# Mixing matmuls of a fused convolution and LoRA layer split into two row tiles of 64 rows, with the parts added afterwards by ScalarE and VectorE

## The diff under test

Each slot becomes a matmul of its own on 64 of the array's rows: slot 0 on partitions 0 to 63, slot 1 on 64 to 127, each with its own PSUM bank. The 64x64 block of a slot lies with its low part beside its high part (`blk_w`: 64 zero columns, high, low), so that one matmul by z_hi makes 128 output rows: rows 0 to 63 of the bank from the high part, rows 64 to 127 from the low part. The second matmul, by z_lo, takes the zero columns and the high part, and adds its product to rows 64 to 127. A third, of 36 rows, takes the LoRA part, sums and biases. A half-tile thus has six matmuls of 64 or 36 rows in place of four of 128 or 104. Its result lies in two halves of two banks: ScalarE copies them into y (four copies of 64x512, two in the first and last pair), and VectorE adds two y's to x (in the first and last pair two direct additions of 64x512 and one of y). y has one place for each of the two additions. Banks rotate between `out_ps`, `t_ps` with `spare_ps`, and in the last tile the product groups. The orders of the engines' bodies are moved accordingly; the fills of b_sel and t_parts get other rows.

```diff
+GROUPS = 2
 SLOT_ROWS = GROUPS * RANK
-NCASE = NLORA + 1
-MISC = GROUPS * SR
-SUM_ROWS = GROUPS
-BIAS = MISC + SLOTS * SUM_ROWS
-UP_ROWS = BIAS + 2
-TM_ROWS = BIAS - MISC
-UP_DMAS = SLOTS * 2 + 1
+SUM_ROWS = 2
+CASE_ROWS = SLOT_ROWS + SUM_ROWS
+UP_ROWS = CASE_ROWS + 2
+MISC = CHAN + SLOT_ROWS
+UP_FIRST = SLOTS * 3
+UP_DMAS = SLOTS * 2
...
-        blk_f = sb("blk_f", [P, 2, P])
-        blk_place = slab("blk_slab", 2 * 2 * P * 4)
-        blk_hi = at("blk_hi", [P, 2, P], blk_place, F32R)
-        blk_lo = at("blk_lo", [P, 2, P], blk_place + 2 * P * 4, F32R)
+        blk_f = sb("blk_f", [P, 2, CHAN])
+        blk_place = slab("blk_slab", (UP_W + BIAS_W) * 4)
+        blk_w = at("blk_w", [P, 2, BLK_W], blk_place, F32R)
         up_hi = at("up_hi", [P, UP_W + BIAS_W], blk_place, F32R)
-        up_lo = sb("up_lo", [P, UP_W + BIAS_W], F32R)
+        y_place = slab("y_slab", 2 * HALF * 4)
+        y = at("y", [P, 2, HALF], y_place)
...
+        group_banks = [[group[:, n, :] for n in range(SLOTS)] for group in (group_x, group_a)]
+        out_banks = [ps_h[:] for ps_h in out_ps]
+        tile_banks = [ps_i[:] for ps_i in tile_ps]
...
+        SLOT = [slice(n * CHAN, (n + 1) * CHAN) for n in range(SLOTS)]
+        def is_direct(q):
+            return is_pair(q, 0) or is_pair(q, LAST)
+        def copied_by(q, i, h, n):
+            if is_pair(q, 0):
+                return 2 * (2 * i + h) + n
+            if is_pair(q, LAST):
+                return 8 + (LAST - 1) * 16 + 2 * (2 * i + h) + n
+            return q * 16 + (4 * (2 * i + h) + n - 8)
+        def first_by(q, i, h):
+            return q * 4 + (2 * i + h + 1 - 4)
+        def direct_by(q, i, h):
+            return (0 if is_pair(q, 0) else 8) + 2 * (2 * i + h + 1)
+        def banks_of(q, i, h):
+            if is_pair(q, LAST) and i == 1:
+                return group_banks[h]
+            if h == 1 and (i == 0 or is_pair(q, 0)):
+                return tile_banks
+            return out_banks
...
             def blk_high(q, i):
                 if is_pair(q, 0):
-                    act.wait_ge(blk_first, 2 * SLOTS)
+                    act.wait_ge(blk_first, 2)
                 else:
                     act.wait_ge(half_done, half_by(q - 1, i, 1))
-                    act.wait_ge(blk_in[i], q * 16 * SLOTS)
-                act.activation(blk_hi[:, i, :], blk_f[:, i, :], ACT.Copy).then_inc(blk_hi_ready, 1)
+                    act.wait_ge(blk_in[i], q * 16)
+                act.activation(blk_w[:, i, CHAN:2 * CHAN], blk_f[:, i, :], ACT.Copy).then_inc(blk_hi_ready, 1)
             def t_high(q, i):
                 act.wait_ge(t_mixed, tile_by(q, i))
-                act.activation(t_parts[0:MISC, i, :], tile_ps[i][0:MISC, 0:P], ACT.Copy).then_inc(t_hi_ready, 1)
+                if is_pair(q, 0):
+                    act.wait_ge(ones_made, 2)
+                for n in range(SLOTS):
+                    rows = slice(n * CHAN, n * CHAN + SLOT_ROWS)
+                    act.activation(t_parts[rows, i, 0:CHAN], tile_ps[i][rows, 0:CHAN], ACT.Copy).then_inc(t_hi_ready, 1)
+            def copy_parts(q, i, h):
+                banks = banks_of(q, i, h)
+                act.wait_ge(half_done, half_by(q, i, h))
+                if is_direct(q):
+                    if not (is_pair(q, 0) and i == 0 and h == 0):
+                        act.wait_ge(half_added, half_by(q, i, h) - 1)
+                    else:
+                        act.wait_ge(b_red_ready, 1)
+                        act.wait_ge(ws_out, 16 * SUM_ROWS)
+                elif is_pair(q, 1) and i == 0 and h == 0:
+                    act.wait_ge(half_added, half_by(q, i, h) - 1)
+                else:
+                    act.wait_ge(first_added, first_by(q, i, h) - 1)
+                act.activation(y[SLOT[0], 1, :], banks[0][SLOT[1], :], ACT.Copy).then_inc(half_copied, 1)
+                act.activation(y[SLOT[1], 1, :], banks[1][SLOT[0], :], ACT.Copy).then_inc(half_copied, 1)
+                if is_direct(q):
+                    return
+                act.wait_ge(half_added, half_by(q, i, h) - 1)
+                for n in range(SLOTS):
+                    act.activation(y[SLOT[n], 0, :], banks[n][SLOT[n], :], ACT.Copy).then_inc(half_copied, 1)
...
                 z21_high(q - 1)
-                if not is_pair(q, PLAIN_PAIRS):
-                    left_high(q, "A22", (q - 1, "P4"))
+                copy_parts(q - 2, 1, 1)
+                left_high(q, "A22", (q - 1, "P4"))
                 z22_high(q - 1)
                 blk_high(q - 1, 1)
-                if not is_pair(q, PLAIN_PAIRS):
-                    copy_p1(q)
-                    for i in (1, 0):
-                        t_high(q - 1, i)
+                copy_p1(q)
+                for i in (1, 0):
+                    t_high(q - 1, i)
                 left_high(q, "S1", (q, "P1"))
                 left_high(q, "S4", (q, "P2"))
+                copy_parts(q - 1, 0, 0)
                 z11_high(q)
+                copy_parts(q - 1, 0, 1)
                 if more:
                     left_high(q + 1, "S3", (q, "P7"))
+                    copy_parts(q - 1, 1, 0)
                     left_high(q + 1, "A11", (q, "P5"))
                     blk_high(q, 0)
                     left_high(q + 1, "A12", (q, "P3"))
                     left_high(q + 1, "S2", (q, "P6"))
                 else:
                     blk_high(q, 0)
+                    copy_parts(q - 1, 1, 0)
                     z22_high(q)
+                    copy_parts(q - 1, 1, 1)
                     blk_high(q, 1)
                     t_high(q, 1)
                     z12_high(q)
                     t_high(q, 0)
-                    act.wait_ge(half_done, half_by(q - 1, 1, 1))
                     for n in range(NPART):
                         z21_high_last(n)
+                    for i in range(2):
+                        for h in range(NH):
+                            copy_parts(q, i, h)
...
             def blk_low(q, i):
                 dve.wait_ge(blk_hi_ready, blk_by(q, i))
-                dve.tensor_tensor(blk_lo[:, i, :], blk_f[:, i, :], blk_hi[:, i, :].bitcast(F32), ALU.subtract).then_inc(blk_lo_ready, 1)
+                dve.tensor_tensor(blk_w[:, i, 2 * CHAN:], blk_f[:, i, :], blk_w[:, i, CHAN:2 * CHAN].bitcast(F32), ALU.subtract).then_inc(blk_lo_ready, 1)
             def t_low(q, i):
-                dve.wait_ge(t_hi_ready, tile_by(q, i))
-                ranks = t_parts[0:MISC, i, :]
-                dve.scalar_tensor_tensor(out=ranks, in0=ranks.bitcast(F32), scalar=const["low_rows"][0:MISC, 0:1],
-                                         in1=tile_ps[i][0:MISC, 0:P], op0=ALU.mult, op1=ALU.add).then_inc(t_lo_ready, 1)
+                for n in range(SLOTS):
+                    rows = slice(n * CHAN, n * CHAN + RANK)
+                    dve.wait_ge(t_hi_ready, (tile_by(q, i) - 1) * SLOTS + n + 1)
+                    dve.tensor_tensor(t_parts[rows, i, CHAN:], tile_ps[i][rows, 0:CHAN], t_parts[rows, i, 0:CHAN].bitcast(F32),
+                                      ALU.subtract).then_inc(t_lo_ready, 1)
...
-            def add_x(q, i, h, result=None):
+            def add_x(q, i, h):
+                if is_direct(q):
+                    banks = banks_of(q, i, h)
+                    dve.wait_ge(x_in[i], (q + 1) * 16)
+                    dve.wait_ge(half_done, half_by(q, i, h))
+                    for n in range(SLOTS):
+                        dve.tensor_tensor(xo[SLOT[n], i, HALVES[h]], banks[n][SLOT[n], :], xo[SLOT[n], i, HALVES[h]],
+                                          ALU.add).then_inc(direct_added, 1)
+                    dve.wait_ge(half_copied, copied_by(q, i, h, 2))
+                    dve.wait_ge(direct_added, direct_by(q, i, h))
+                    dve.tensor_tensor(xo[:, i, HALVES[h]], y[:, 1, :], xo[:, i, HALVES[h]], ALU.add).then_inc(half_added, 1)
+                    return
                 dve.wait_ge(x_in[i], (q + 1) * 16)
-                dve.wait_ge(half_done, half_by(q, i, h))
-                dve.tensor_tensor(xo[:, i, HALVES[h]], out_ps[h][:] if result is None else result, xo[:, i, HALVES[h]],
-                                  ALU.add).then_inc(half_added, 1)
+                dve.wait_ge(half_copied, copied_by(q, i, h, 2))
+                dve.tensor_tensor(xo[:, i, HALVES[h]], y[:, 1, :], xo[:, i, HALVES[h]], ALU.add).then_inc(first_added, 1)
+                dve.wait_ge(half_copied, copied_by(q, i, h, 4))
+                dve.wait_ge(first_added, first_by(q, i, h))
+                dve.tensor_tensor(xo[:, i, HALVES[h]], y[:, 0, :], xo[:, i, HALVES[h]], ALU.add).then_inc(half_added, 1)
...
                 z_low(q - 1, "21", u[:, 2, :, :])
                 left_low(q, "A22")
                 z_low(q - 1, "22", c22_raw[:])
+                add_x(q - 2, 1, 1)
                 blk_low(q - 1, 1)
                 for i in (1, 0):
                     t_low(q - 1, i)
                 left_low(q, "S1")
                 make_c11(q)
```

(157 more changed lines are left out.)

117 lines of the change are left out of this document (72 added, 45 removed).

## The program it belongs to

```python
x = x + ffn(cond(x, cond_128), ...)        # x: 64 batches, 64 channels, 1024 values

def cond(x, embedding, ...):               # a mixed 1x1 convolution for each batch
    h = gelu(embedding @ W0 + b0, approximate=False)
    h = gelu(h @ W1 + b1, approximate=False)
    att = softmax((h @ W2 + b2) / 1.0)
    agg_w = einsum('bk,koi->boi', att, weight[..., 0])     # 64x64 for each batch
    agg_b = att @ bias_k
    return einsum('boi,bih->boh', agg_w, x) + agg_b[:, :, None]

def ffn(x, weight, bias, lora_A, lora_B, starts):          # 1024 to 1024, LoRA of rank 16
    y = einsum('bsd,od->bso', x, weight) + bias
    seg = searchsorted(starts, arange(64), side='right') - 1
    adapter = clip(seg - 1, 0, 2)
    lo = einsum('bsr,bor->bso', einsum('bsd,brd->bsr', x, lora_A[adapter]), lora_B[adapter])
    return y + where(seg > 0, lo, 0)
```

## The kernel as it stood

| | |
|---|---|
| median of three runs | 426.22 us (426.03 to 426.25) |
| the profiled execution's own time, and its span | 426.37 us, 424.5 us |
| busy in the span: PE, DVE, ACT | 420.1, 318.9, 159.8 us (99%, 75%, 38%) |
| granted TensorE clock, mean | 0.999 |
| P1 of three consecutive pairs begins | 124.56, 149.51, 174.46 us |
| DMA | 76.69 MB, mean 181 GB/s |
| chain that ended last | PE 99% |

### Profiler output for the unedited kernel

One profiled execution on the slowest core, in us unless ns is written; L12 is line 12 of the kernel. 1 busy time (PEld: TensorE's weight loads), 2 busy tenths in 40 slices (PEclk: granted clock), 3 DMA queues, 4 the chain that ended last, 5 costly groups with the idle time before them and its releaser, 6 DMA issues.

```text
span 424.5 us, 9786 instructions
## 1 busy us (share of the span) xinstructions
PE 420.1 (99%) x3176; PEld 406.0 (96%) x3176; DVE 318.9 (75%) x607; ACT 159.8 (38%) x305; POOL 4.0 (1%) x16
## 2 busy tenths in 40 slices
PE   9999999999999999999999999999999999999996
PEld 9999998999999999999999999999999999999995
DVE  3698967987776868767696776869677685967666
ACT  4778883342331414233141422414132241413311
POOL 2001000000000000000000000000000000000000
PEclk9999999999999999999999999999999999999999
DMA  7997846848464363845536374563637546364455
GB/s 259 315 307 170 294 138 220 269 141 240 145 186 147 118 206 108 238 144 173 160 110 196 125 239 143 160 173 109 188 134 221 160 137 187 111 191 138 145 177 203
DMA packets 37504, 76.69 MB, mean 181 GB/s; under 512 B 14808, under 2 KB 17020, under 8 KB 37488
## 3 DMA queue, kind: packets, MB, share of 16 engines
q1 hardware_dynamic: 37200, 75.93, 57.8%
q10 hardware_dynamic: 288, 0.55, 0.4%
HBM read 57.69 MB, written 18.77 MB: 180 GB/s over the span
## 4 chain that ended last, share of the span: by engine, by line
PE 99%; DVE 0%; issue 0%; DVEq 0%
PE group_a L1267 39%; PE group_x L1267 29%; PE out_ps L1306 10%; PE group_x L1240 6%; PE group_a L1240 6%; PE out_ps L1313 3%; PE spare_ps L1211 2%; PE t_ps L1285 1%; PE spare_ps L1285 1%; PE spare_ps L1330 0%; PE out_ps L1330 0%; PE group_x L1306 0%; DVE xo L976 0%; PE group_x L1313 0%; PE t_ps L1319 0%; PE out_ps L1365 0%
## 5 line engine op out<-in xcount | busy, mean ns | idle before, releaser
L1267 PE MATMUL group_a<-wa_hi,xs 128*128 128x268 f32 x896 | 175.7, 287 | 0.0
L1267 PEld LDWEIGHTS group_a<-wa_hi,xs 128*128 128x128 f32 x896 | 143.4, 188 | 1.8
L1267 PE MATMUL group_x<-wa_hi,xs 128*128 128x268 f32 x672 | 132.4, 287 | 0.0
L1267 PE MATMUL group_a<-wa_lo,xs 128*128 128x268 f32 x448 | 128.2, 286 | 0.0
L1267 PEld LDWEIGHTS group_x<-wa_hi,xs 128*128 128x128 f32 x672 | 107.5, 188 | 0.7
L648 ACT ACTIVATE xs<-raw 128x512 fp32r<-128x512 f32 x84 | 52.5, 626 | 121.9 <-PE group_x L1267 80.9
L1267 PE MATMUL group_x<-wa_lo,xs 128*128 128x268 f32 x336 | 96.2, 286 | 0.0
L1267 PEld LDWEIGHTS group_a<-wa_lo,xs 128*128 128x128 f32 x448 | 84.5, 189 | 1.7
L656 ACT ACTIVATE z_hi<-u 128x536 fp32r<-128x536 f32 x44 | 28.6, 653 | 94.7 <-PE out_ps L1313 83.0
L1267 PEld LDWEIGHTS group_x<-wa_lo,xs 128*128 128x128 f32 x336 | 63.3, 188 | 0.7
L901 DVE TENSOR_TENSOR xs<-raw,xs 128x512 fp32r<-128x512 f32 x84 | 57.7, 688 | 2.2 <-ACT xs L648 2.1
(11 more groups left out here) (141 smaller groups left out, 464.8 us busy)
## 6 DMA issues: line engine op xcount, KB each, us to landing
xo<-in_x SPq DMA_DIRECT2D x32, 512.0 KB, 4.1
out<-xo SPq DMA_DIRECT2D x30, 512.0 KB, 2.7
b_sel<-up_scratch SPq DMA_DIRECT2D x64, 192.0 KB
raw<-in_x_t SPq DMA_DIRECT2D x36, 256.0 KB, 4.4
raw<-in_x_t SPq DMA_DIRECT2D x14, 512.0 KB, 5.4
wn_sb<-in_w_rows SPq DMA_DIRECT2D x8, 512.0 KB, 7.5
w_raw<-in_wa SPq DMA_DIRECT2D x6, 536.0 KB, 9.7
mix_scratch<-mix SPq DMA_DIRECT2D x1, 1024.0 KB, 6.4
```

What stands on the lines that cost most here:

```text
L1267: mm = pe.matmul(group[:, part, 0:PART], xs[:, place, x_part, own], w_part[:, c, cols], start=(c == 0 and k == 0), stop=(c == HK - 1 and k ...
```

## Timing with the edit

New time over old: 1.149, so slower.

The changed kernel takes 489.43 us (489.32 to 490.46, four runs) against 426.12 us (426.00 to 426.25, four runs): 1.149 times the time, 95% interval 1.147 to 1.151. It is 63 us slower where 418 us was forecast.

A forecast was written before the change was run, and what follows sets the result against it. TensorE was taken to bound the kernel: 426.2 us, less 14.9 for row tiles and 2 for LoRA matmuls, plus 2 for waits, 1.5 for first pairs and 4.9 for the tail, gave 418 us, range 411 to 438.

The forecast's parts named there:

- The sum: Whole kernel: 426.2 - 14.9 - 2 + 2 + 1.5 + 4.9, about 418 us.
- TensorE bounds the kernel before: Steady state: TensorE busy for all of a 24.60 us window, VectorE for 18.47 and ScalarE for 7.93 us.
- The row tiles run at the same time: Half-tiles: six matmuls cost three steps, 0.70 us instead of 0.93; over 64 half-tiles 14.9 us go.
- 1.05 less was forecast: Period of a pair: expected to shrink to about 23.9 us.
- The way to a slower kernel: Passages between 128-row and 64-row matmuls: 0.16 us twice in some 60 stretches, 19 us, about 437 us; slower overall 0.37.
- about 2 us of waits: TensorE: engines wait for each other with y held once, although VectorE's 21.1 and ScalarE's 17.5 us fit; 2 us added.
- 1.5 us for the first pairs: Start of the kernel: the first pairs were to add 1.5 us.
- The tail grows by 4.9 us: Last four half-tiles: three VectorE operations each, some 1.95 us against TensorE's 0.70; VectorE ends about 4.9 us later.
- single rivals: Whole kernel: array emptying at passages, about 437 us, or no overlap of tiles, about 460 us; slower overall 0.37.

The follow-up runs named there:

- another kernel whose program is the same up to that point: Changed kernel with fills of 32 and 2 rows, one addition everywhere, and a middle pair's first half-tile moved beside its second: 442.88 us in one run.

## Looking back

### Why the prediction was wrong

The largest single cause was not in the forecast at all: the number of rows in a DMA. The sum had no term for any transfer, and this is the first step that failed. The change joins the fetch of LoRA rows and weight sums into fills of 34 rows of 4 KB. They run on two of the 16 DMA engines (a busy share of 0.10 to 0.14 for four microseconds, near 2/16), and the 512 KB store issued behind them lands in 7.3 us instead of 2.7. The next x is loaded into the stored buffer, the addition waits for it, and the period of a pair becomes 27.85 us instead of 24.95. With these fills alone cut into 32 and 2 rows, the store landed in 2.7 us and the kernel took 463.5 us in place of 489.4: 26.0 of the 63.3 us. With only the fills of the kernel before cut from 48 rows into 34 and 14, that one took 484.1 us in place of 426, in one run. The other 37 us are in the points below. With the fills cut, the span is 38.0 us longer than before: 16.9 us ahead of the third pair, 12.3 in the next twelve periods (6.6 by the row tiles, 5.7 by the second addition and its copies), 1.3 in the next pair and 7.4 at the end.

- **TensorE bounds the kernel before.** This was right: the chain was 99% TensorE, and VectorE's and ScalarE's load left room.
- **The row tiles run at the same time, so a half-tile costs three steps, 0.70 us, and 14.9 us go.** The first half holds: the two slots start within 0.01 us. The second step that failed is this price. A lone half-tile costs 1.09 us, as the passage between 128-row and 64-row matmuls costs about 0.39 us a stretch, and before it cost 0.93. With the extra additions taken away, TensorE was busy without a gap and its period was 25.50 us: 0.55 more a pair than before, where 1.05 less was forecast. In a change whose gain was to be 0.23 us for each half-tile, this cost takes all of it.
- **The way to a slower kernel, that the array empties twice in a stretch (0.16 us each, about 437 us in all).** This was right in kind, and by its own price, 0.32 us against a gain of 0.23, it should have been the likelier case: 0.39 was measured. Two half-tiles side by side took 0.44 us off the period. The Trainium skill, "TensorEngine Tiling (Array Packing)", Key Properties, states that a change of tiling mode drains TensorE; the trace agrees, with about 0.2 us lost at each of the two passages.
- **VectorE's and ScalarE's added work fits into the period, with about 2 us of waits.** It fits by busy time (21.9 and 17.7 us in a period of 26.0). The waits were sized too low: with the fills cut, a second addition and its copies cost 25.98 instead of 25.50 us a pair, 5.7 us over twelve periods.
- **1.5 us for the first pairs.** Wrong by ten times: 15.5 us. The first pair's half-tiles occupy the banks into which the next pair's small matmul is to write, and only one product stands between them. TensorE waits 2.3, 5.7 and 3.8 us in three places, and its granted clock is lower for some microseconds behind a wait. With only one addition everywhere, 12.7 us were still lost there, and 10.0 us in another kernel whose program is the same up to that point; two executions can thus differ by 2.7 us here. Most of the loss is not the extra additions'. What remains is the banks, the order and ScalarE's copies; how they divide was not tried apart and stays open.
- **The tail grows by 4.9 us, as VectorE has three operations of some 1.95 us for each of the last half-tiles.** It grew, but by 9.4 us, by 7.4 with the fills cut, and VectorE's operations are only one of two causes. A half-tile took 2.24 us. With two of the three operations left out it still took 2.10, and the last stretch was still 5.1 us longer than before: the two copies of 0.59 us and the addition of 0.69 us take turns at the one y. The forecast had no term for that hand-over.
- **The range, 411 to 438 us.** Its upper end came from single rivals. The passages, the waits, the first pairs and the tail all came at once, to about 37 us, and the fills on top of them.

The windows at the start of the changed kernel show the lower clock (its share is the third value from the end; 1.00 is 2.4 GHz, 0.50 is 1.2):

```profile
80.00:87.00 7.00, 1.35 (x12) 1.16 (x11) 6.63 (x12) 1.92 (x4) 0.00 (x0) 0.84 0.29 102
87.00:92.50 5.50, 5.50 (x28) 5.36 (x29) 2.06 (x6) 1.49 (x5) 0.00 (x0) 0.58 0.42 158
92.50:99.00 6.50, 6.50 (x50) 5.41 (x50) 6.08 (x14) 4.40 (x8) 0.00 (x0) 1.00 0.30 97
...
105.00:111.00 6.00, 5.89 (x35) 5.23 (x36) 2.24 (x6) 4.48 (x9) 0.00 (x0) 0.72 0.33 119
```

TensorE was busy for 1.35 of 7 us, and in the next 5.5 us the granted clock was 0.58 on average, so that those matmuls lost, by estimate, about 0.42 x 5.5 = 2.3 us. After the wait of 3.8 us the mean was 0.72 from 105 to 111 us, by the same estimate another 1.7 us.

### What to carry to other kernels

When a change alters the row count of a DMA, look at its divisors before its bytes: fills of 34 rows of 4 KB delayed what was queued behind them far longer than fills of 32 and 2 rows did (a store landed in 7.3 us against 2.7), and a store that lands late may come back as a late load. Row tiles of 64 rows pay only where several of their steps stand together: here three steps (0.70 us) carried 0.39 us of passage, where four full steps cost 0.93, and six steps together cost 1.79 us, where eight full steps cost 1.87. When a result comes out in more parts than before, price the parts' hand-over in the first and last pairs, where nothing hides it.

### What was unexpected in the hardware

Fills cut into 34 and 14 rows slowed the kernel before by 58 us, more than twice what the fills of 34 rows cost the changed kernel (26 us), although the store was late in both. In the kernel before, TensorE itself waited for what was queued behind the fills (35.6 us); in the changed kernel VectorE waited for x (36.3 us). The same 512 KB store landed in 2.7 us behind fills of 48 or of 32 and 2 rows, in 7.3 us behind fills of 34 and in 6.4 behind fills of 34 and 14. And the cost of a stretch of row tiles showed in four places, the last of them in the following product's first step of 0.23 us instead of 0.12, which is behind the stretch that one would measure.
